# Softmax denominators moved within the SBUF and inverted on VectorE, with a reordered first layer norm and inner layer norm, in an eight-core transformer kernel

**Profiler page.** How to read it: one execution, slowest core, us unless ns; L and a number is a source line. 1 busy time by engine, 2 the same in 40 slices (tenths; PEclk the granted TensorE clock), 3 DMA queues, 4 the chain that set the end, 5 groups by cost and what they waited for, 6 DMA issues and landing times.

```text
span 2455.9 us, 31868 instructions; the slowest of 8 cores (2442.2 to 2455.9 us)
## 1 busy us (share of the span) xinstructions
PE 2119.8 (86%) x9744; PEld 858.1 (35%) x9936; DVE 986.7 (40%) x1431; ACT 1189.6 (48%) x1473; POOL 775.2 (32%) x983
## 2 busy tenths in 40 slices
PE   4899999999978787667999999997777899999994
PEld 2432222222223332223444444442222344444443
DVE  5644444444425745656222212125665522222213
ACT  2169999999995226675232112004666423112100
POOL 2222222222204536564312511225555321321100
PEclk8899999999999998999999999999989899999996
DMA  8120000000014501020464465520002164545437
GB/s 207 33 44 9 10 1 9 10 1 1 1 69 91 180 1 18 5 39 14 65 91 61 66 88 77 100 43 10 9 5 47 27 98 60 81 74 76 82 60 248
DMA packets 59359, 135.73 MB, mean 55 GB/s; under 512 B 6464, under 2 KB 11072, under 8 KB 59200
## 3 DMA queue, kind: packets, MB, share of 16 engines
q0 software_dynamic: 45376, 84.95, 23.2%
q1 hardware_dynamic: 13824, 48.75, 6.2%
HBM read 201.83 MB, written 16.78 MB: 89 GB/s over the span
## 4 chain that ended last, share of the span: by engine, by line
PE 65%; ACT 10%; issue 8%; DMA 8%; DVE 5%; POOL 3%; DVEq 0%; SPq 0%; ACTq 0%; another core or an unknown queue 0%; POOLq 0%
PE SC L1572 23%; PE CX L1663 6%; PE CX L670 6%; PE FL L1663 6%; PE SC L656 5%; ACT E L709 5%; PE FL L556 4%; PE FL L988 3%; DMA x1s<-xt 2%; PE SC L493 2%; PE SC L952 2%; PE FL L1223 2%; DMA wvo<-wv_r 2%; PE CX L1168 2%; ACT Ei L1143 2%
## 5 line engine op out<-in xcount | busy, mean ns | idle before, releaser
L1572 PE MATMUL SC<-hn,w 128*128 128x512 bf16 x2698 | 600.9, 382 | 20.5 <-DVE h L1599 11.8
L709 ACT ACTIVATE E<-SC,negB 128x1024 bf16<-128x1024 f32 x512 | 539.1, 1119 | 24.0 <-PE SC L656 21.1
L1572 PEld LDWEIGHTS SC<-hn,w 128*128 128x128 bf16 x2752 | 270.3, 98 | 350.0 <-issue 31.7
L1599 DVE SCALAR_TENSOR_TENSOR h<-SC,params,gg 128x512 bf16<-128x512 f32 (+1 forms) x176 | 131.9, 750 | 495.2 <-ACT gg L1583 486.0
L1583 ACT ACTIVATE gg<-SC,params 128x512 bf16<-128x512 f32 x168 | 115.2, 687 | 436.7 <-PE SC L1572 436.6
L670 PE MATMUL CX<-E,va 128*128 128x512 bf16 x995 | 298.4, 381 | 5.1 <-issue 2.5
L656 PE MATMUL SC<-qT,kT 64*128 64x512 bf16 x1024 | 201.0, 386 | 40.3 <-ACT E L709 32.8
L592 POOL TENSOR_TENSOR sq<-qraw 128x512 bf16<-128x512 bf16 x64 | 66.6, 1040 | 351.8 <-DVE qraw L567 351.8
L556 PE MATMUL FL<-hT,wqk 128*128 128x512 bf16 x496 | 173.5, 386 | 1.3 <-issue 1.3
L1663 PE MATMUL CX<-h,w 128*128 128x512 bf16 x691 | 153.9, 379 | 3.1 <-DMA w<-w_t 2.4
L1541 POOL DMA_DIRECT2D w<-w1g_t x84 | 45.0, 535 | 349.5 <-PE SC L1572 348.0
(11 more groups left out here) (151 smaller groups left out, 2652.4 us busy)
## 6 DMA issues: line engine op xcount, KB each, us to landing
w<-w_t POOLq DMA_DIRECT2D x64, 352.0 KB, 5.9
w<-w1a_t POOLq DMA_DIRECT2D x84, 256.0 KB, 5.0
w<-w1g_t POOLq DMA_DIRECT2D x84, 256.0 KB, 4.2
ctxT<-x SPq DMA_DIRECT2D x16, 512.0 KB, 19.7
xt<-x SPq DMA_DIRECT2D x16, 512.0 KB, 4.5
x1s<-xt SPq DMA_DIRECT2D x16, 512.0 KB, 5.3
xr<-x1s SPq DMA_DIRECT2D x16, 512.0 KB, 5.8
out<-xr SPq DMA_DIRECT2D x16, 512.0 KB, 6.7
```

What stands on the lines that cost most here:

```text
L709: e.activation(E[n % 4], SC[n % 2], AF.Exp, bias=negB[:, g % 2:g % 2 + 1], scale=0.125).then_inc(*ex.up(g, n))
L1572: m = e.matmul(ps, w1[w1_slot(ms, k)][:, c * 128:(c + 1) * 128], hn[:, c, hf * 512:(hf + 1) * 512], start=c == 0, stop=c == 7)
L1599: e.scalar_tensor_tensor(h2[r, u, hf * 512:(hf + 1) * 512], SC[0][r, b], b1a_sb[r, l, u:u + 1], gg[n % 2][r, :], ALU.add, ALU.mult).then_i ...
```

**Old kernel.**

- time, median of 3 runs: 2459.55 us (2452.18 to 2464.39)
- the profiled execution's own time: 2458.3 us
- its span, slowest core (all cores): 2455.9 us (2442.2 to 2455.9)
- busy: PE, VectorE, ScalarE, GpSimd: 2119.8, 986.7, 1189.6, 775.2 us
- 400 to 600 us (outer attention): PE, VectorE, ScalarE, GpSimd: 189.42, 89.33, 191.42, 50.15 us
- 1080 to 1140 us (end of the first inner attention): the same: 40.22, 38.76, 42.55, 36.61 us
- first value matmul, end of the last context matmul: 27.6, about 762.5 us
- centering on GpSimd (L1421), mean: 1.337 us

**Computes.**

```python
def reference(X, ...):
    x = X                                             # 8 x 2048 x 1024
    # outer layer: 16 heads of 64, full attention over the 2048 tokens of a sequence
    h = layernorm(x)
    q, k, v = heads(h @ Wq + bq), heads(h @ Wk + bk), heads(h @ Wv + bv)
    q, k = rope3d(q), rope3d(k)
    attn = softmax(q @ k.T * 64 ** -0.5)
    x = x + (attn @ v) @ Wo + bo
    # inner block on layernorm(x): two layers, each with 8 heads and a window of 512
    y = layernorm(x)
    for l in range(2):
        h = shift_token(y)
        q, k, v = split(h @ wqkv[l])
        q, k = rotary_xpos(l2norm(q) * qs[l], l2norm(k) * ks[l])
        y = y + local_attention(q, k, v) @ wo[l]
        h = layernorm(shift_token(y)) * lg[l] + lb[l]
        a, g = split(h @ w1[l] + b1[l])               # 2730 each
        y = y + (a * gelu(g)) @ w2[l] + b2[l]
    return x + y
```

**Patch.** The outer denominators go to their head's partitions by two transfers within the SBUF on the SyncE queue, and VectorE takes their reciprocal in four pieces of 128 columns between steps 6 and 12 of the next stage. The kernel differs in three more places. In the first phase, loads of x and of constants wait for earlier tiles, the normalisation moves from VectorE to ScalarE, the value matmuls take the first 512 columns of four tiles before the second 512 and use four PSUM banks in turn, and the memset of the ones is cut into one per tile of 128 tokens. In the inner layers, the centering of the first layer norm half goes from GpSimd to VectorE, casts to bf16 go from GpSimd to ScalarE, and sums, squares and feed-forward units stand in another order. In the feed-forward part, the Ln and Exp of two rstd move behind the last unit.

```diff
-        def act_recip(e, g, s, part):
-            before = (g, s - 1) if s else (g - 1, 3) if g else None
-            if part == 0:
-                e.wait_ge(*cx_ev.at(g, s, 0))
-                if before:
-                    e.wait_ge(*dn_r.at(*before))
-                e.activation(lden[0:64, :], CA[64:128, :], AF.Ln).then_inc(*dn_l.up(g, s, 0))
-            elif part == 1:
-                e.wait_ge(*cx_ev.at(g, s, 1))
-                e.activation(lden[64:128, :], CB[0:64, :], AF.Ln).then_inc(*dn_l.up(g, s, 1))
-            else:
-                e.wait_ge(*dn_l.at(g, s, 1))
-                if before:
-                    e.wait_ge(*cx_out.at(*before, 1))
-                e.activation(rden, lden, AF.Exp, scale=-1.0).then_inc(*dn_r.up(g, s))
-
         def act_outer(e):
             for g in range(DC):
                 for n in range(64):
                     act_exp(e, g, n)
-                    if n % 16 in (4, 6, 8) and (g or n >= 16):
-                        act_recip(e, *((g, n // 16 - 1) if n >= 16 else (g - 1, 3)), n % 16 // 2 - 2)
                 if g + 1 < DC:
                     act_bound(e, g + 1)
-            for part in range(3):
-                act_recip(e, 7, 3, part)
+
+
+        def sp_den(e, g, s):
+            before = (g, s - 1) if s else (g - 1, 3) if g else None
+            if before:
+                e.wait_ge(*dn_r.at(*before, 3))
+            e.wait_ge(*cx_ev.at(g, s, 0))
+            e.dma_start(lden[0:64, :], CA[64:128, :]).then_inc(*dn_a.up(g, s, by=16))
+            e.wait_ge(*cx_ev.at(g, s, 1))
+            e.dma_start(lden[64:128, :], CB[0:64, :]).then_inc(*dn_b.up(g, s, by=16))
 
                 e.wait_ge(*cx_out.at(*(g, s - 1, 1) if s else (g - 1, 3, 1)))
-                e.wait_ge(*dn_r.at(*(g, s - 1) if s else (g - 1, 3)))
             e.tensor_copy(CA, CX[:, 0:512]).then_inc(*cx_ev.up(g, s, 0))
             e.tensor_copy(CB, CX[:, 512:1024]).then_inc(*cx_ev.up(g, s, 1))
+        def dve_ctx_recip(e, g, s, part):
+            e.wait_ge(*dn_a.at(g, s))
+            e.wait_ge(*dn_b.at(g, s))
+            c = slice(part * 128, (part + 1) * 128)
+            e.reciprocal(rden[:, c], lden[:, c]).then_inc(*dn_r.up(g, s, part))
+
         def dve_ctx_scale(e, g, s):
-            e.wait_ge(*dn_r.at(g, s))
-            e.wait_ge(*cx_ev.at(g, s, 1))
+            e.wait_ge(*dn_r.at(g, s, 3))
             for h, c in ((0, CA), (1, CB)):
                 p = slice(64 * h, 64 * h + 64)
                 e.tensor_tensor(ctxT[p, g, s * 512:(s + 1) * 512], c[p, :], rden[p, :],
...
-                    if n % 16 == 11 and (g or n >= 16):
+                    if n % 16 in (6, 8, 10, 12) and (g or n >= 16):
+                        dve_ctx_recip(e, *(g, n // 16 - 1) if n >= 16 else (g - 1, 3), n % 16 // 2 - 3)
+                    if n % 16 == 13 and (g or n >= 16):
                         dve_ctx_scale(e, *(g, n // 16 - 1) if n >= 16 else (g - 1, 3))
                 if g + 1 < DC:
                     dve_bound(e, g + 1)
             dve_ctx_evict(e, 7, 3)
+            for part in range(4):
+                dve_ctx_recip(e, 7, 3, part)
             dve_ctx_scale(e, 7, 3)
...
         def sp_oproj(e):
-            e.wait_ge(*v_ev.at(NT - 1, 1))
+            e.wait_ge(*v_ev.at(2 * NT - 1))
             e.dma_start(b_rep, dw["bo_rep"]).then_inc(*bor.up("bo", by=16))
-            e.wait_ge(*qk_mm.at(7, 7))
-            for t in range(3):
-                sp_x_again(e, t)
-            e.wait_ge(*qk_out.at(7, 7))
-            e.wait_ge(*qk_nrm.at(7, 7))
-            sp_tables(e, 0)
+            for g in range(DC):
+                for s in range(4):
+                    sp_den(e, g, s)
+                    if g == 7 and s == 0:
+                        for t in range(3):
+                            sp_x_again(e, t)
+                        e.wait_ge(*qk_out.at(7, 7))
+                        e.wait_ge(*qk_nrm.at(7, 7))
+                        sp_tables(e, 0)
```

The first phase:

```diff
-            for t in (1, 2, 3, 4):
+            for t in (1, 2, 3):
                 sp_x_tile(e, t)
+
+            e.wait_ge(*h_rdy.at(0))
+            sp_x_tile(e, 4)
+            e.dma_start(par, dw["par"]).then_inc(*cst.up("par", by=16))
+            e.wait_ge(*h_rdy.at(1))
             e.dma_start(b_rep, dw["bv_rep"]).then_inc(*bvr.up("bv", by=16))
+            e.wait_ge(*h_rdy.at(2))
             sp_x_tile(e, 5)
-            e.dma_start(par, dw["par"]).then_inc(*cst.up("par", by=16))
+            e.dma_start(cosO, dconst["cosO"]).then_inc(*cst.up("cos", by=16))
+            e.wait_ge(*h_rdy.at(3))
             sp_x_tile(e, 6)
-            e.dma_start(cosO, dconst["cosO"]).then_inc(*cst.up("cos", by=16))
             e.dma_start(sinO, dconst["sinO"]).then_inc(*cst.up("sin", by=16))
             sp_x_tile(e, 7)
             e.dma_start(matsf, dconst["matsf"]).then_inc(*cst.up("matsf", by=16))
             e.dma_start(qks, dw["qks_rep"]).then_inc(*cst.up("all", by=16))
             for t in range(8, NT):
                 sp_x_tile(e, t)
+
+
+        V_ORDER = ([(t, 0) for t in range(4)] + [(t, 1) for t in range(4)]
+                   + [(t, h) for t in range(4, NT) for h in range(2)])
+        V_STEP = {th: n for n, th in enumerate(V_ORDER)}
...
+            if ph == 0:
+                e.wait_ge(*bst.at(ph, t))
+                e.tensor_scalar(nmean[:, t % 2:t % 2 + 1], bnm[:, t % 2, 0:1], -1.0, None, ALU.mult,
+                                ALU.bypass).then_inc(*bst.up(ph, t, "neg"))
...
-                if 1 <= t <= NT:
-                    dve_ln1_apply(e, t - 1)
...
+                    dve_v_evict(e, 2 * t - 10)
+                    dve_v_evict(e, 2 * t - 9)
             dve_bound(e, 0)
 
-        def dve_ln1_apply(e, t):
-            e.wait_ge(*rrs.at(0, t))
-            if t >= 2:
-                e.wait_ge(*h_tp.at(t - 2))
-            e.tensor_scalar(h1[t % 2], XS[t % 8], bnm[:, t % 2, 0:1], rstd[:, t % 2:t % 2 + 1],
-                            ALU.subtract, ALU.mult).then_inc(*h_rdy.up(t))
-
-        def dve_v_evict(e, t):
-            for h in range(2):
-                e.wait_ge(*v_mm.at(t, h))
-                pairs = lambda a: a[:, h * 512:(h + 1) * 512].rearrange("p (a d) -> p a d", a=8)
-                e.tensor_tensor(va[:, t, :, 2 * h, :], pairs(SC[t % 2]), pairs(b_rep), ALU.add).then_inc(*v_ev.up(t, h))
+        def dve_v_evict(e, n):
+            t, h = V_ORDER[n]
+            e.wait_ge(*v_mm.at(n))
+            pairs = lambda a: a.rearrange("p (a d) -> p a d", a=8)
+            e.tensor_tensor(va[:, t, :, 2 * h, :], pairs(BANK[n % 4]), pairs(b_rep[:, h * 512:(h + 1) * 512]),
+                            ALU.add).then_inc(*v_ev.up(n))
...
+                    i = t % 2
+                    e.wait_ge(*bst.at(0, t, "neg"))
+                    e.wait_ge(*rrs.at(0, t))
+                    e.activation(nmr[:, i:i + 1], rstd[:, i:i + 1], AF.Identity,
+                                 scale=nmean[:, i:i + 1]).then_inc(*rrs.up(0, t, "mean"))
+                    e.wait_ge(*rrs.at(0, t, "mean"))
+                    if t >= 2:
+                        e.wait_ge(*h_tp.at(t - 2))
+                    e.activation(h1[i], XS[t % 8], AF.Identity, bias=nmr[:, i:i + 1],
+                                 scale=rstd[:, i:i + 1]).then_inc(*h_rdy.up(t))
...
-            e.memset(va[:, :, :, 1, :], 1.0).then_inc(*vones.up("ones"))
...
+                for t in range(4 * s, 4 * s + 4):
+                    e.memset(va[:, t, :, 1, :], 1.0).then_inc(*vones.up(t))
...
+        def pe_v(e, n):
+            t, h = V_ORDER[n]
+            e.wait_ge(*hT_ev.at(t))
+            if n >= 4:
+                e.wait_ge(*v_ev.at(n - 4))
+            for c in range(DC):
+                if t == 0 and c % 2 == 0:
+                    e.wait_ge(*wv_ld[4 * h + c // 2].at("wv"))
+                i = e.matmul(BANK[n % 4], HT(c, t * 128, 128), wvo[:, c, h * 512:(h + 1) * 512],
+                             start=c == 0, stop=c == 7)
+            i.then_inc(*v_mm.up(n))
...
-                if 4 <= t < NT + 4:
-                    e.wait_ge(*hT_ev.at(t - 4))
-                    pe_v(e, t - 4)
-                if t >= 5 and s < 4:
+                if 3 <= t < NT + 3:
+                    pe_v(e, 2 * t - 6)
+                    pe_v(e, 2 * t - 5)
+                if 0 <= s < 4:
                     for j in (2 * s, 2 * s + 1):
                         if r == 0:
                             pe_qk_proj(e, 0, j, 0, 8)
-                        elif r == 2:
+                        elif r == 1:
                             pe_qk_rot(e, 0, j)
```

The inner layers (the queue of ScalarE, act_iwo_rest, is reordered in the same manner and is left out here):

```diff
+                for s, c in WO_UNITS.get(M, ()):
+                    dve_iwo_add(e, l, s, c)
...
-                for s, c in WO_UNITS.get(M, ()):
-                    dve_iwo_add(e, l, s, c)
                 if M == 54 + 14:
                     dve_ln_var(e, l, 0)
                 if M >= 54 + 16:
+                    dve_ln_center(e, l, 0, M - 54 - 16)
                     dve_ln_scale(e, l, 0, M - 54 - 16)
...
```

(165 more changed lines are left out.)

**Outcome.** Faster: a run takes 3.3% less time than it did.

The changed kernel takes 2377.5 us; measured against each other, its runs and those of the kernel before stand as 0.9669 (95% interval 0.963 to 0.9708), which is 81 us of 2460. The profiled execution took 2377.05 us, its slowest core 2375.5 us.

A forecast was written before the change was run, and what follows sets the result against it. It took PE to become the limit in seven of eight outer head pairs; 2459.5 less 17 (outer attention), 10 (start) and 8 (inner layers) gave 2424.5 us, predicted as 2425, range 2398 to 2450 us.

The forecast's parts named there:

- the reason given for the outer attention: Outer attention: taking three activations off ScalarE gains only until PE becomes the limit, in seven of eight head pairs.
- the inner layers, 8 us forecast: End of inner attention: centering to VectorE and casts to ScalarE cut PE's 16.9 us waits by 4 us per layer.
- The outer attention, 17 us forecast: Outer attention: 17 us in seven head pairs plus 6 us in the last, less 6 us for VectorE's reciprocals.
- not 58 us, because PE becomes the limit: Outer attention: removing 1.8 us per stage from ScalarE gains 0.6 us in 28 stages, 1.6 us in the last four.
- 6 us were taken off for VectorE's reciprocals: Outer attention: four reciprocals per stage on VectorE cost 6 us in all, including a tail 2 to 4 us longer.
- The rival: Outer attention: reciprocal pieces of 1 us or more cost 56 us over 28 stages, leaving 2480 us; slower by over 0.5%: 0.06.
- The first phase, 10 us forecast: Start: deferred loads, half-column value matmuls and normalisation off VectorE save 10 of PE's 13.1 us waits for value weights.

**Why the prediction was wrong.**

The direction was right, and so was the reason given for the outer attention; the size was not: 35 us were forecast, 81 us (ratio 0.9669) came, and 2377.5 us lie under the range of 2398 to 2450 us. No single cause carries the 81 us. The largest is the removal of the denominators' Ln and Exp from ScalarE: with them alone put back, the changed kernel was 29 us slower. Then come the first phase (18 us when put back), the block between inner attention and feed-forward part (15), the two rstd between Gelus (14) and the order of mask and square on GpSimd (12). Together they make 88 us for 81 measured; with intervals of 4 us and more either way on each, that fits parts that hardly interact.

- **Where the sum failed most: the inner layers, 8 us forecast, about 35 measured.** The forecast took one term only, the waits of the output projection for VectorE's sums, 4 us per layer; that block gained 5.5 us per layer (103.5 to 92.4 us in both). Two other edits stood in the diff and got no term. Moving the Ln and Exp of two rstd (the reciprocals of the standard deviation) behind the last Gelu took eight table loads of 1.28 us from between the Gelus (four come back behind the last ones), and with them four waits of PE of 2.85 us and a lower clock of PE behind two of these, 1.65 us each: with only these put back, the feed-forward matmuls took 355.4 instead of 340.0 us. And putting the square ahead of the mask on GpSimd gained 7.7 us in the two inner attentions; with it undone they took 466.5 instead of 457.8 us. Both could be read in the trace of before: the waits for the square, 36 us, and PE's waits of 2.8 us in a stretch where ScalarE is mostly idle.
- **The outer attention, 17 us forecast, 28.8 measured (32.6 less 3.8 in the tail).** The step "not 58 us, because PE becomes the limit" held: PE's wait for exponentials fell from 32.8 to 2.0 us and ScalarE's for PE grew from 21.1 to 32.8. The sizes were off. A stage gained 0.8 us on average in seven pairs, not 0.6, and 2.1 us in the last pair, not 1.6: 7 x 3.3 + 8.5 = about 32 us. And 6 us were taken off for VectorE's reciprocals. With copies in their place about 5 us came back at the borders of pairs (the 3.3 are net of these) and 0.4 in the tail. The tail grew by 3.8 us, within the 2 to 4 us that the forecast gave the reciprocals there, but that is luck: most of it belongs to the transfers, which the forecast put at nothing. Behind the last stage VectorE sits idle for 5.2 us until they have landed.
- **The rival (a piece of 1 us that delays rotation and norm matmuls by 2 us per stage) had the price right and the effect wrong.** A reciprocal of 128 columns takes 0.94 us, yet with a copy in its place three stages of four kept their length. VectorE was busy 45% of the outer attention before and 64% after (89.33 and 127.17 us of 200), and the four pieces stand in gaps. They cost only where something waits right behind them: 0.7 us at each border of two pairs, where PE waits for the bound that VectorE forms for the next pair.
- **The first phase, 10 us forecast, 16.4 measured, and by another way.** The forecast took 10 of the 13.1 us that PE waited for the value weights. These waits went, but a wait of 15.1 us for the first query weights came. Most of the gain lies between 60 and 120 us, where PE is busy 59 of 60 us instead of 51, as the tiles h come earlier: two waits of 4.0 us for h are gone there, and with them the granted clock of 0.50 that stood behind each (sixteen value matmuls in 5.5 and 6.0 us instead of 3.6). With the whole first phase put back the kernel was 18 us slower. Which part of it brings the tiles earlier is open: the trace of before has sine products and statistics on VectorE ahead of the late normalisation, but the changed kernel both moves the normalisation to ScalarE and reorders VectorE's queue, and no run has the two apart.

**What to carry to other kernels.**

Give every edit in a diff its own row and its own term, also the small ones: here two edits that move a few lines were worth 26 us of 81. On an engine with time to spare, look for what stands between an instruction that PE waits for and its input: a pair of table loads there cost PE 2.85 us each time and at half of the places a lower clock as well, while four slow operations put into gaps cost nothing as long as nothing waited right behind them. And an engine that stops being the limit gives back only the other's waits for it (33 us of 58 here), so price a removal by those waits and not by the time removed. For a wait of PE, look at the granted clock behind it too: four of 2.85 us cost 14.7 us here and not 11.4.

**What the runs showed of the hardware.**

- A reciprocal on VectorE is slow: four pieces of 128 columns in a row take 3.39 us, 6.6 ns per column, and four copies of the same tiles 0.74 us, 1.4 ns per column, a factor of 4.6. The Trainium skill, "VectorE: DVE Perf Modes", section "First, the fixed hardware budget", has the reciprocal as an iterated divide with a repeat count of 8. No run here shows the repeats; what they show is the factor of 4.6 over a copy.
- A transfer of 64 partitions x 512 float32 within the SBUF lands 2.3 us after its issue (median of 64), fast enough for the next stage. The last two, issued beside loads of weights and of x, took 4.6 and 5.1 us.
- A wait of PE can cost more than it lasts, and its length alone does not tell. Of four waits of 2.84 us in the feed-forward part, two were followed by about 3.4 us at a granted clock of 0.50 to 0.58 and two by a clock of 1.00, the same ones on all eight cores; 64 matmuls behind the former took 15.63 us instead of 13.98.
